# Delta rule: the SiLU of a pair's values moves from the head of its own iteration to the end of the one before

### What does this kernel compute?

```python
def step(S, xs):
    qt, kt, vt, gt, bt = xs
    S = S * jnp.exp(gt)[..., None, None]
    kv = jnp.einsum('bhk,bhkv->bhv', kt, S)
    delta = (vt - kv) * bt[..., None]
    S = S + jnp.einsum('bhk,bhv->bhkv', kt, delta)
    o = jnp.einsum('bhk,bhkv->bhv', qt * scale, S)
    return (S, o)
```

### What does the change do?

`silu_values` is issued for the next pair, `c`, ahead of the Exp table load that ends the iteration, and no longer for pair `n` behind `decay(1, n)`. The call for pair 0, ahead of the loop, stays.

```diff
@@ ScalarE's step(i); n = i + 1, c = i + 2
                 if out:
                     solved(0, i)
-                if inverts and n > 0:
-                    silu_values(n)
                 if inverts:
                     values(0, n)
                     values(1, n)
@@
                 if n == STEPS - 1:
                     silu_z(1, n)
                 if comes:
+                    silu_values(c)
                     act.activation(warm[:, 1:2], warm[:, 0:1], ACT.Exp).then_inc(s["warm"], 1)
                     decay(0, c)
```

### Where does the old version spend its time?

The page is one execution under the profiler, slowest core; times in us unless marked ns, Lnnn a source line. Parts: engine busy times, 40 slices in busy tenths (PEclk is TensorE's granted clock), DMA queues, the critical chain, the costliest instruction groups (busy, mean ns, idle before and its releaser), DMA issues. The chain is left out here.

```text
span 1211.8 us, 34405 instructions; the slowest of 8 cores (1179.1 to 1211.8 us)
## 1 busy us (share of the span) xinstructions
PE 1108.7 (91%) x14746; PEld 867.7 (72%) x14746; DVE 833.2 (69%) x1940; ACT 551.7 (46%) x1250; POOL 202.2 (17%) x118
## 2 busy tenths in 40 slices
PE   4999999999999997988888998898998999888898
PEld 3444447788888886977767876687876877766797
DVE  6586674655555447577888687887878878764597
ACT  2554313423231222555565554655556665464362
POOL 2121132313030031100040100400104010012000
PEclk9888888999999999699999899998999999999999
DMA  7700002212001001300010003100031000201340
GB/s 231 253 25 1 0 1 98 89 52 77 1 35 70 1 1 30 125 3 3 3 37 3 4 3 107 37 3 4 4 106 37 3 4 3 107 2 72 126 155 18
DMA packets 21544, 58.52 MB, mean 48 GB/s; under 512 B 2320, under 2 KB 7696, under 8 KB 18320
## 3 DMA queue, kind: packets, MB, share of 16 engines
q1 hardware_dynamic: 21392, 56.33, 13.7%
HBM read 55.80 MB, written 0.52 MB: 46 GB/s over the span
## 5 line engine op out<-in xcount | busy, mean ns | idle before, releaser
L2364 PE MATMUL banks<-x_hi,ups 128*128 128x256 f32 x768 | 177.4, 307 | 6.5 <-PEq L29 2.7
L1952 DVE SCALAR_TENSOR_TENSOR b_conv<-b_raw,b_taps,b_conv 128x256 f32<-128x256 f32 x312 | 147.2, 514 | 38.5 <-ACT b_conv L1635 35.6
L2364 PEld LDWEIGHTS banks<-x_hi,ups 128*128 128x128 f32 x768 | 132.6, 197 | 12.5 <-issue 5.1
L2364 PE MATMUL banks<-x_lo,ups 128*128 128x256 f32 x384 | 111.0, 289 | 0.0
L1092 PE MATMUL banks<-x_hi,ups 128*128 128x512 f32 (+1 forms) x384 | 103.9, 357 | 2.6 <-PEq L29 2.6
L1009 DVE TENSOR_TENSOR f_h<-banks,f_silu 128x512 f32<-128x512 f32 (+1 forms) x48 | 28.6, 600 | 108.4 <-PE banks L1092 96.2
L1092 PEld LDWEIGHTS banks<-x_hi,ups 128*128 128x128 f32 x384 | 68.7, 191 | 13.0 <-issue 2.9
L2364 PEld LDWEIGHTS banks<-x_lo,ups 128*128 128x128 f32 x384 | 75.8, 198 | 1.7 <-issue 0.7
L1706 ACT COPY b_small_X<-banks 128x128 f32<-128x128 f32 x160 | 39.0, 266 | 82.5 <-PE banks L2455 54.6
L558 PE MATMUL banks<-a_xc,a_w_in 128*128 128x512 f32 x144 | 76.1, 699 | 0.0
L1618 ACT COPY b_raw<-banks 128x512 f32<-128x512 f32 x48 | 28.2, 587 | 103.7 <-PE banks L2364 103.7
(11 more groups left out here) (350 smaller groups left out, 2643.8 us busy)
## 6 DMA issues: line engine op xcount, KB each, us to landing
stage<-in_b_qkvz SPq DMA_DIRECT2D x8, 1024.0 KB, 9.6
stage<-in_ffn_gate SPq DMA_DIRECT2D x7, 1024.0 KB, 7.0
stage<-in_ffn_up SPq DMA_DIRECT2D x7, 1024.0 KB, 5.4
stage<-in_ffn_down SPq DMA_DIRECT2D x6, 1024.0 KB, 5.2
b_w_z<-in_b_qkvz SPq DMA_DIRECT2D x8, 512.0 KB, 4.9
b_o_cur<-in_b_out SPq DMA_DIRECT2D x4, 1024.0 KB, 5.6
a_w_in<-in_a_in SPq DMA_DIRECT2D x4, 768.0 KB, 14.2
a_gate<-in_x SPq DMA_DIRECT2D x2, 1024.0 KB, 9.4
```

The costliest lines, as they stand in the source:

```text
L1952: dve.scalar_tensor_tensor(conv[:, i, b, :], raw[:, i, b, tap:tap + 2 * P], taps[:, HEADS * (q // PAIRS) + b, i, tap:tap + 1], conv[:, i, ...
L2364: mm = pe.matmul(flat(bank[i % 2])[:, 2 * P * b:2 * P * (b + 1)], wt[:, k, b, i * P:(i + 1) * P], xt[:, k, at:at + 2 * P], start=(k == 0 a ...
```

### How fast was the old version?

| | |
|---|---|
| time, median of 3 | 1211.19 us (1208.03 to 1214.3) |
| the profiled execution | 1213.61 us, span of its slowest core 1211.8 us |
| cores of that execution | 1179.1 to 1211.8 us |
| TensorE matmul busy | 1108.7 us (91%) |
| VectorE busy | 833.2 us (69%) |
| ScalarE busy | 551.7 us (46%) |
| GpSimd busy | 202.2 us (17%) |
| ScalarE table loads at the SiLU of the values (L1652) | 16, 1283 ns each |
| ScalarE table loads at the dummy Exp (L1848) | 15, 1283 ns each |
| SiLU of the values (L1652) | 16, 1057 ns each |
| delta rule in the trace | about 515 to 1125 us |

### What was predicted before the run?

The prediction took TensorE's ordered list to set the pace. About 3.5 us gained and about 4.8 us lost sum to +1.3 us, giving 1212.5 us, with a range of 1205 to 1218 us.

### What happened to the run time?

Slower: a run takes 1.2% more time than it did.

| | before | with the change |
|---|---|---|
| first comparison, median | 1212.49 us | 1226.41 us |
| ratio, 95% interval | | 1.0123 (1.009 to 1.0156) |
| second comparison, on another occasion, median | 1214.98 us | 1225.76 us |
| ratio, 95% interval | | 1.0087 (1.0067 to 1.0107) |

The change is slower, by 11 to 14 us. I had forecast no difference that could be told.

The account below looks back on a forecast made before the run.

Parts of the forecast that it names:

- Where the load goes: On ScalarE, no table load disappears; the 1.28 us load moves from the iteration's head to ahead of the keys' SiLU.
- The gain: At TensorE's iteration head, about 3.5 us in all, with about 0.9 us in each of three iterations behind a turn's end.
- Two waits made one: At TensorE's iteration head, earlier values only lengthen the wait for VectorE's transpose; gain 0.1 us in each of nine iterations.
- The loss, and the step that failed: Ahead of the keys' SiLU, in three iterations whose next pair opens a turn, the 1.28 us load is exposed whole: 3.8 us.
- The smaller loss: On ScalarE, where weights are cast between the keys' SiLU and level 4's copies: 0.3 us lost, three times.
- The SiLU at the end: At the iteration's end, the values' SiLU of 1.06 us mostly falls into ScalarE's later idle time.
- The strongest way to the other side: At TensorE's iteration head, all 11.2 us of waiting come back, keys' load absorbed: 1200 us; over 0.5% faster, chance 0.13.
- The range: For the whole kernel, 1205 to 1218 us, with a chance of 0.74 for a time within 0.5%.

### Why was the prediction wrong?

The forecast was 1212.5 us, a sum of 3.5 us gained and 4.8 us lost. The time was 1226.4 us in the first comparison and 1225.8 us in the second, 11 to 14 us above the kernel before. The main cause is the SiLU table load, which the change moved ahead of the keys' SiLU. In the three iterations whose next pair opens a turn it lengthens TensorE's wait at level 4 from 0.77 to 2.20 us. Behind that wait a stretch at half clock began in 26 of 48 places (two profiles, eight cores, three iterations), and in none of the 48 in the kernel before. Those three iterations lost 9 to 10 us together. With the load put back at the head of just these three, they lost 2 us, and the ratio to the kernel before was 1.0011 (0.9982 to 1.004), against 1.0087 (1.0067 to 1.0107) for the change on the same chip.

Point by point:

- **Where the load goes.** I said that no load disappears and that it moves ahead of the keys' SiLU. Right: 15 loads of 1283 ns stand there. The Trainium skill, ScalarE: Activation LUTs, section What ACT_TABLE_LOAD costs, states the same 1283 ns for a load, whatever the set, and the trace agrees.
- **The gain.** I said that the wait for the values would mostly be replaced by the wait for VectorE's transposes, and that it would be real only behind a turn's last pair, 0.9 us in each of three iterations. Right in kind: the values' 11.2 us vanished and the other wait grew from 11.8 to 22.6 us. Where neither kernel had half clock, the three iterations gained 0.6 to 1.2 us each, as counted. What I left out is that in the kernel before the half clock began behind 25 of 48 of these waits of 1.70 us. With the wait gone, and the load back in its place, it began behind none, and the three iterations gained 4 to 7 us. In the change they gained only 1 to 4 us, since the half clock of the level 4 wait ran on into them.
- **Two waits made one.** For nine iterations, the three whose next pair opens a turn among them, I counted a gain of 0.1 us each, as earlier values only lengthen the wait for the transposes. The time spent waiting did stay about the same: 0.79 and 0.80 us became one wait of 1.77 us. But in the kernel before half clock began behind 4 of 387 waits of 0.5 to 1.3 us for values or transposes, and in the change behind 50 of 144 of the joined waits of 1.76 to 1.95 us. The iterations outside the three and the three behind them lost 4 to 5 us together, and lost as much with the load back at the head. That the half clock behind the joined waits makes this loss is argued from the clock rows; no run took these waits alone away.
- **The loss, and the step that failed.** The sentence was that a load of 1.28 us ahead of the keys "is exposed whole: 3.8 us". The delay was of that size: the wait grew by 1.43 us, and in the 13 places of the change without any half clock the distance between level 5 copies was 38.1 us instead of 36.6. But I priced the delay at the clock of before. Behind the longer gap the granted clock was 0.50 over 6 us, 16 matmuls of level 5 took 1.97 us instead of 1.11, and such iterations came to 40 us and more. The term of 3.8 us measured 8 us: the three iterations sum to 120.5 us in the change and to 112.4 us with the load put back in just them. The 2 us that stay against before come with the joined waits of the point above. A pause of 1.04 us in the same place of the kernel before, with nothing else changed, cost 1.9 us each time. Filling the gap with 8 idle matmuls took the half clock out of all 24 level 5 groups and 3.3 us out of the three iterations.
- **The smaller loss.** Where weights are cast between the keys' SiLU and level 4, I counted 0.3 us three times. In the first of these iterations, where only one of the cores compared had any half clock, the distance is 37.5 us before, 38.2 us in the change and 37.6 us with the load back at the head, so the load costs 0.6 to 0.7 us there, twice what I counted. The sum over the three grew by 1.8 to 3.0 us, but by 2.0 us with the load back at the head too, so it isn't all the load's.
- **The SiLU at the end.** I said that its 1.06 us falls mostly into later idle time. That holds within 3 us: with the SiLU done a second time at the end of each iteration of the kernel before, the delta rule took 580.2 to 584.7 us on cores 4 to 7, against 575.8 to 584.9 us over the cores before, and the three iterations sum to 111.0 us against 110.4.
- **The strongest way to the other side,** all 11.2 us of waiting coming back, didn't happen: the wait for the transposes took its place, 22.6 us instead of 11.8.
- **The range** ended at 1218 us since nothing in my sum could change the clock.

In the first two profiles the last feed-forward layer made another 7.3 us of difference on the slowest cores, at a granted clock of 0.81 against 1.00. Nothing ties that to the change: profiled again on one chip, four of eight cores had it in either kernel. How much of the 14 us of the first comparison it made wasn't measured run by run. The second comparison's 10.8 us agree with the delta rule's 9 to 13 us.

### What carries over to other kernels?

Ahead of moving a table load, follow it to the next function that needs it, and look in each kind of iteration at whether ScalarE goes straight from there into something that TensorE waits for; here 12 of 15 places had room or nearly so, and 3 hadn't. When a change makes a wait of TensorE longer, or joins two short waits into a long one, price the time behind it at half clock too, not just the wait; and look in the kernel before for waits that already have the half clock behind them, since taking one away is worth more than its length. When two profiles are compared, take the stage lengths of all cores first, as half of a difference between the slowest cores can be a clock that comes to either kernel.

### What did the runs show of the hardware?

- A stretch at half clock began at the end of a wait of TensorE, or within 2.4 us behind it, in 26 of 48 places for the wait of 2.20 us, in 15 of 24 for one of 1.81 us, in 50 of 144 for those of 1.76 to 1.95 us, in 25 of 48 for one of 1.70 us in the kernel before (2 of 24 in the kernel with the pause), in 4 of 387 for those of 0.5 to 1.3 us for values or transposes in the kernel before, and in none of 96 for one of 0.77 us (two profiles of the kernel before, two with the load back). With 8 matmuls in the gap of 2.20 us it began behind none of 24.
- Stretches at a granted clock of 0.81 came to two neighbouring cores at a time (in the second profile of the kernel before cores 2 and 3, and 4 and 5, had 0.81 in the last layer, and cores 0, 1, 6 and 7 had 1.00) and made that layer 84 instead of 77 us. The Trainium skill, TensorE: Matmul & The Clock Gate, section Seeing it yourself, describes a limiter at 13/16 of the clock, 0.81, that takes a whole die once three of its cores run dense matmuls. The level agrees with the trace; the extent doesn't, since here one half of a die had it and the other hadn't.
